# Two attention layers on one core: ten probability slots, one value block per half, shared split x tiles, a new order of steps

**Profile.** How to read it: one execution, slowest core, us unless ns; L and a number is a source line. 1 busy time by engine, 2 the same in 40 slices (tenths; PEclk the granted TensorE clock), 3 DMA queues, 4 the chain that set the end, 5 groups by cost and what they waited for, 6 DMA issues and landing times.

```text
span 763.3 us, 11000 instructions
## 1 busy us (share of the span) xinstructions
PE 678.1 (89%) x4150; PEld 470.8 (62%) x4150; DVE 342.7 (45%) x606; ACT 271.6 (36%) x512; POOL 96.6 (13%) x89
## 2 busy tenths in 40 slices
PE   3998899999999898899999898899999898888795
PEld 2765666766656666575656666575657566565363
DVE  5624551737543424436543424346552434345603
ACT  1223334343145342342244343432244343332061
POOL 5502300230010011050010002050010003000000
PEclk9889899999989999999989999999989999998787
DMA  8743110010000031010000031010000030000002
GB/s 240 188 105 123 50 52 1 20 52 2 1 1 1 0 111 52 21 52 1 1 2 0 1 110 52 20 53 1 1 1 1 1 110 11 1 11 1 0 1 69
DMA packets 22445, 29.04 MB, mean 38 GB/s; under 512 B 10979, under 2 KB 14227, under 8 KB 22400
## 3 DMA queue, kind: packets, MB, share of 16 engines
q1 hardware_dynamic: 20816, 22.57, 10.5%
q0 software_dynamic: 1584, 5.80, 2.3%
HBM read 17.16 MB, written 9.60 MB: 35 GB/s over the span
## 4 chain that ended last, share of the span: by engine, by line
issue 50%; PE 27%; DVE 10%; POOL 8%; ACT 2%; DMA 2%; POOLq 0%; SPq 0%; DVEq 0%; ACTq 0%
PE bank L1045 18%; PE bank L991 2%; POOL XL L539 2%; PE bank L1273 2%; DVE cmax L926 1%; DMA loaded_Wq<-in_Wq 1%; POOL CAS_sb L506 1%; POOL KB0L_sb L506 1%; POOL KB0H_sb L506 1%; DVE nmax L883 1%; POOL XH L542 1%; DVE PO L902 1%; DVE o L846 1%; DVE nmax L817 1%; PE bank L1121 1%
## 5 line engine op out<-in xcount | busy, mean ns | idle before, releaser
L608 ACT ACTIVATE P<-bank 128x512 f32<-128x512 f32 x80 | 45.7, 596 | 114.4 <-PE bank L1126 80.7
L680 ACT ACTIVATE PO<-bank 128x384 f32<-128x384 f32 x128 | 54.5, 497 | 47.8 <-PE bank L1045 47.5
L926 DVE TENSOR_REDUCE cmax<-bank 128x1 f32<-128x512 f32 x96 | 59.6, 680 | 24.5 <-PE bank L1045 24.5
L1273 PE MATMUL bank<-PO,X1N_sb 128*64 128x192 f32 x512 | 58.3, 368 | 0.0
L817 DVE TENSOR_REDUCE nmax<-bank 128x8 f32<-128x512 f32 x64 | 40.4, 685 | 23.6 <-PE bank L1045 23.5
L1273 PEld LDWEIGHTS bank<-PO,X1N_sb 128*64 128x64 f32 x512 | 36.2, 151 | 16.6 <-issue 9.8
L1045 PE MATMUL bank<-nmaxT,ones_sb 128*128 128x512 f32 x112 | 45.4, 405 | 0.0
L1045 PE MATMUL bank<-GS_sb,CAS_sb 96*128 96x512 f32 x96 | 37.7, 465 | 5.2 <-DVE cmax L926 4.2
L863 DVE SCALAR_TENSOR_TENSOR X_sb<-bank,bo_sb,X_sb 128x512 f32<-128x512 f32 x24 | 17.8, 749 | 53.9 <-PE bank L1045 53.9
L1045 PE MATMUL bank<-CAS_sb,GS_sb 97*128 97x384 f32 x128 | 39.1, 408 | 3.0 <-DMA CAS_sb<-cmaxT 2.3
L1045 PE MATMUL bank<-PO,V_sb 128*128 128x512 f32 x80 | 37.2, 606 | 3.8 <-ACT PO L651 2.1
(11 more groups left out here) (171 smaller groups left out, 1341.5 us busy)
## 6 DMA issues: line engine op xcount, KB each, us to landing
X_sb<-in_xT POOLq DMA_DIRECT2D x6, 768.0 KB, 4.9
out_T<-x1T SPq DMA_DIRECT2D x8, 512.0 KB, 2.9
X_sb<-in_xT SPq DMA_DIRECT2D x2, 768.0 KB, 10.5
scratch_V<-early_V SPq DMA_DIRECT2D x1, 1280.0 KB, 6.8
V_sb<-scratch_V SPq DMA_DIRECT2D x4, 320.0 KB, 3.4
GS_sb<-q1H SPq DMA_DIRECT2D x16, 64.0 KB, 2.0
out_T<-x1T SPq DMA_DIRECT2D x8, 128.0 KB, 2.9
KT<-scratch_KT SPq DMA_DIRECT2D x4, 192.0 KB, 2.7
```

Of the source, the lines that this page charges most:

```text
L608: R0.read(nc.scalar.activation(P0[:, i % SLOTS], R0.bank("sT", s, i)[:], ACT.Exp, scale=SCALE0), "sT", s, i)
L680: R1.read(nc.scalar.activation(PCA[:, n % CSLOTS], R1.bank("csT", p, kt)[:, 0:PC], ACT.Exp, scale=SCALE1), "csT", p, kt)
L926: R1.read(nc.vector.tensor_reduce(cmax2[:, m, s:s + 1], R1.bank("cmax", m, s)[:], axis=AX.X, op=ALU.max), "cmax", m, s)
L1273: last = nc.tensor.matmul(sums1[64 * i:64 * i + 64, 0:C], X1N[:, kt, head:head + 64], PCA[:, n % CSLOTS, C * i:C * i + C], start=(kt == 0) ...
```

**Starting point.**

| what | before |
| --- | --- |
| median of 3 runs | 764.3 us |
| the profiled execution | 765.18 us, span 763.3 us |
| mean granted TensorE clock | 0.942 |
| TensorE matmul busy | 678.1 us (89%) |
| VectorE busy | 342.7 us (45%) |
| ScalarE busy | 271.6 us (36%) |
| GpSimd busy | 96.6 us (13%) |

**Task.**

```python
# layer 0: 20 heads of 16
q, k, v = x @ Wq, ctx @ Wk, ctx @ Wv
x = softmax(q k^T / 4) v @ Wo + bo + x
# layer 1: 8 heads of 40; the last 4 context rows ("ca") go another way
hs   = mha(x @ Wq, enc @ Wk, enc @ Wv)
ca1  = einsum('btc,th->bch', ca, Wq_ca)[:, indices]   # channel queries
ca1  = mha(ca1, x, x)                                 # softmax over the 1024 rows
ca2  = mha(ca1 @ Wq, ca @ Wk_ca, ca @ Wv_ca)
x    = (hs + ca2) @ Wout + b_out + x
```

**Modification.** It gives P0 ten slots instead of four and moves the three value products of each half behind all ten scores; makes X1H and X1L the same memory as XH and XL; places X1N and CO over memory that only the start uses (the fill of X1N with ones moves behind the stores of the context) and P3S inside PO; lets layer 1 wait for parts of its key blocks instead of all; and reorders the step lists.

```diff
-SLOTS = 4
-ATTEND0 = ([("sT", 0), ("sT", 1), ("sT", 2), ("sT", 3)], [("sT", 4), ("sT", 5), ("pv", 0)],
-           [("sT", 6), ("sT", 7)], [("sT", 8), ("sT", 9), ("pv", 1)], [("pv", 2)])
+ATTEND0 = ([("sT", 0), ("sT", 1), ("sT", 2)], [("sT", 3), ("sT", 4)], [("sT", 5), ("sT", 6)], [("sT", 7), ("sT", 8)],
+           [("sT", 9)], [("pv", 0), ("pv", 1), ("pv", 2)])
...
...
-         ("output0", 0, 0, 1), ("output0", 0, 0, 2), ("context_done",), ("load1", 0), ("blocks1", 0), ("split1", 0, 0), ("project0", 0, 1, 0), ("project0", 0, 1, 1),
-         ("project0", 0, 1, 2), ("handover", 0, 0), ("project1", 0, 0, 0), ("maxima0", 0, 1, 0),
+         ("output0", 0, 0, 1), ("output0", 0, 0, 2), ("project0", 0, 1, 0), ("project0", 0, 1, 1),
+         ("project0", 0, 1, 2), ("context_done",), ("load1", 0), ("blocks1", 0), ("split1", 0, 0), ("maxima0", 0, 1, 0),
+         ("handover", 0, 0), ("project1", 0, 0, 0), ("maxima0", 0, 1, 1), ("project1", 0, 0, 1), ("maxima0", 0, 1, 2),
...
...
-STEADY = [("handover", 0, 1), ("load_x", 1, 0), ("load0", 1), ("blocks0", 1), ("project1", 0, 1, 0),
-          ("project1", 0, 1, 1), ("split0", 1, 0), ("project1", 0, 1, 2), ("naturals", 0, 1, 0),
+STEADY = [("handover", 0, 1), ("load_x", 1, 0), ("load0", 1), ("project1", 0, 1, 0),
+          ("project1", 0, 1, 1), ("project1", 0, 1, 2), ("split0", 1, 0), ("blocks0", 1), ("naturals", 0, 1, 0),
...
+          ("attend0", 1, 0, 0), ("output1", 0, 1, 0),
+          ("attend0", 1, 0, 1), ("channel_maxima", 0, 5), ("attend0", 1, 0, 2), ("output1", 0, 1, 1),
+          ("attend0", 1, 0, 3), ("channel_maxima", 0, 6), ("output1", 0, 1, 2),
+          ("channel_maxima", 0, 7), ("attend0", 1, 0, 4), ("channel_maxima", 0, 8), ("channel_maxima", 0, 9),
+          ("channel_maxima", 0, 10), ("channel_maxima", 0, 11), ("split0", 1, 1), ("attend0", 1, 0, 5),
...
+          ("channel_values", 0, 6), ("channel_values", 0, 7), ("project0", 1, 1, 2), ("split1", 1, 0),
+          ("maxima0", 1, 1, 0), ("channel_values", 0, 8), ("maxima0", 1, 1, 1), ("channel_values", 0, 9),
+          ("maxima0", 1, 1, 2), ("channel_values", 0, 10), ("maxima0", 1, 1, 3), ("channel_values", 0, 11),
+          ("shift0", 1, 1), ("channel_end", 0), ("tokens", 0), ("tokens_back", 0), ("attend0", 1, 1, 0),
+          ("token_scores", 0), ("attend0", 1, 1, 1), ("token_softmax", 0), ("attend0", 1, 1, 2), ("attend0", 1, 1, 3),
+          ("spread", 0), ("final", 0, 0), ("final", 0, 1), ("load1", 1), ("blocks1", 1), ("attend0", 1, 1, 4),
+          ("project1", 1, 0, 0), ("attend0", 1, 1, 5), ("project1", 1, 0, 1),
...
-        P0 = sb("P0", [P, SLOTS, HALF])
+        P0 = sb("P0", [P, PAIRS0, HALF])
...
-        X1H, X1L = sb("X1H", [P, 3, HALF], F32R), sb("X1L", [P, 2, HALF], F32R)
+        X1H, X1L = XH, XL
...
             def clear():
                 nc.gpsimd.memset(eV1[:], 0.0).then_inc(cleared_values, 1)
-                nc.gpsimd.memset(X1N[:], 1.0).then_inc(cleared_values, 1)
...
             def context_done():
                 pool.wait_ge(stored, STORES)
+                nc.gpsimd.memset(X1N[:], 1.0).then_inc(cleared_values, 1)
...
-                        if i % GROUP == 0:
-                            act.wait_ge(sums0_done, u * 4 + (i // GROUP + 1))
-                        R0.read(nc.scalar.activation(P0[:, i % SLOTS], R0.bank("sT", s, i)[:], ACT.Exp, scale=SCALE0),
+                        if i == 0:
+                            act.wait_ge(sums0_done, u * 4 + 1)
+                        R0.read(nc.scalar.activation(P0[:, i], R0.bank("sT", s, i)[:], ACT.Exp, scale=SCALE0),
...
             def maxima1(b, s, qt):
-                    pe.wait_ge(blocks1_ready, b * 7 + 7)
+                    pe.wait_ge(blocks1_ready, b * 7 + 3)
...
             def scores1(b, s, p):
                 if p == 0:
+                    pe.wait_ge(blocks1_ready, b * 7 + 6)
...
             def channel_maxima(b, part):
+                pe.wait_ge(blocks1_ready, b * 7 + 7)
```

More of the change, by code:

```diff
@@ L160, in ring1_order @@
     yield from (("fin", s, t) for s in range(2) for t in range(3))
-START = [("clear",), ("load_first",), ("keys", 0), ("split_query",), ("split0", 0, 0), ("blocks0", 0),
[5 rows of a table removed]
-         ("context_values", 3), ("store_context",), ("split_weights", 1, "W1"), ("attend0", 0, 0, 3),
[5 rows of a table removed]
-         ("maxima0", 0, 1, 3), ("naturals", 0, 0, 0), ("naturals", 0, 0, 1), ("naturals", 0, 0, 2),
[1 row of a table removed]
+START = [("clear",), ("load_first",), ("keys", 0), ("split_query",),
+         ("split0", 0, 0),
+         ("blocks0", 0), ("project0", 0, 0, 0), ("project0", 0, 0, 1), ("project0", 0, 0, 2),
+         ("values0_of", 0),
+         ("tables", 0), ("split_weights", 0, "Wo0"), ("maxima0", 0, 0, 0), ("split0", 0, 1), ("keys", 1),
+         ("maxima0", 0, 0, 1), ("context_keys",), ("maxima0", 0, 0, 2), ("maxima0", 0, 0, 3), ("shift0", 0, 0),
+         ("tokens_split",), ("context_queries",), ("context_values", 0), ("attend0", 0, 0, 0), ("attend0", 0, 0, 1),
+         ("values0_of", 1), ("attend0", 0, 0, 2), ("context_values", 1), ("attend0", 0, 0, 3), ("values0_of", 2),
+         ("context_values", 2), ("attend0", 0, 0, 4), ("values0_of", 3), ("context_values", 3), ("attend0", 0, 0, 5),
+         ("store_context",), ("split_weights", 1, "W1"), ("split_weights", 2, "W2"),
[6 rows of a table added]
          ("maxima1", 0, 0, 3), ("attend0", 0, 1, 0), ("shift1", 0, 0), ("attend0", 0, 1, 1), ("scores1", 0, 0, 0),
[2 rows of a table removed]
[2 rows of a table added]
          ("reciprocals0", 0, 1), ("normalize0", 0, 1), ("split_o0", 0, 1), ("normalize1", 0, 0), ("split_o1", 0, 0),
@@ L203 @@
           ("scores1", 0, 1, 2), ("scores1", 0, 1, 3), ("maxima0", 1, 0, 0), ("maxima0", 1, 0, 1),
[4 rows of a table removed]
[L208 to L216, removed]
@@ L217 @@
-          ("maxima0", 1, 1, 3), ("token_scores", 0), ("shift0", 1, 1), ("token_softmax", 0), ("attend0", 1, 1, 0),
-          ("spread", 0), ("final", 0, 0), ("attend0", 1, 1, 1), ("final", 0, 1), ("project1", 1, 0, 0),
[4 rows of a table removed]
[6 rows of a table added]
+          ("channel_maxima", 0, 7), ("attend0", 1, 0, 4), ("channel_maxima", 0, 8), ("channel_maxima", 0, 9),
+          ("channel_maxima", 0, 10), ("channel_maxima", 0, 11), ("split0", 1, 1), ("attend0", 1, 0, 5),
+          ("channel_shift", 0), ("reciprocals0", 1, 0), ("normalize0", 1, 0),
@@ L223 @@
+          ("channel_values", 0, 0), ("split_o0", 1, 0), ("channel_values", 0, 1), ("channel_values", 0, 2),
[5 rows of a table added]
+          ("shift0", 1, 1), ("channel_end", 0), ("tokens", 0), ("tokens_back", 0), ("attend0", 1, 1, 0),
[4 rows of a table added]
+          ("naturals", 1, 0, 1), ("naturals", 1, 0, 2), ("naturals", 1, 0, 3), ("maxima1", 1, 0, 0),
[1 row of a table added]
           ("split_o0", 1, 1), ("shift1", 1, 0), ("output0", 1, 1, 0), ("scores1", 1, 0, 0), ("output0", 1, 1, 1),
@@ L276, in layers @@
         GS = sb("GS_sb", [97, S], F32R)
-        X1N = sb("X1N_sb", [P, KT, H1 * XW + 64 - XW])
         nmaxT0, nmaxT1 = sb("nmaxT0", [P, HALF], F32R), sb("nmaxT1", [P, HALF], F32R)
-        CO = sb("CO_sb", [P, PAIRS1, C])
         KT0 = sb("KT0", [P, 2, 3, NK])
@@ L302, in layers @@
             eVW = early("VW", [3 * HT, B, F], F32R)
+        X1N = sb("X1N_sb", [P, KT, H1 * XW + 64 - XW])
+        CO = sb("CO_sb", [P, PAIRS1, C])
         KT1, TOK = sb("KT1", [P, 2, 3, NK]), sb("TOK_sb", [3 * HT, C])
@@ L310, in layers @@
         x1T = sb("x1T", [P, 3, S])
-        X1H, X1L = sb("X1H", [P, 3, HALF], F32R), sb("X1L", [P, 2, HALF], F32R)
+        X1H, X1L = XH, XL
         q1H, q1L = sb("q1H", [P, 3, HALF], F32R), sb("q1L", [P, 3, HALF], F32R)
         nmax1 = sb("nmax1", [P, QT, H1])
+        with ExitStack() as inner:
+            inner.enter_context(nc.sbuf_tensor("PO1_front", [P, (1 + PAIRS1) * HALF], F32))
+            P3S = inner.enter_context(nc.sbuf_tensor("P3S", [96, 2, HALF], F32R))
         PO = sb("PO1", [P, (3 + PAIRS1) * HALF])
@@ L329, in layers @@
         P3 = sb("P3", [CH, 2, 3, HT], F32R)
-        P3S = sb("P3S", [96, 2, HALF], F32R)
         home |= raw | const
@@ L636, in naturals @@
             def naturals(b, s, qt):
+                if isinstance(b, int) and b + s + qt == 0:
+                    act.wait_ge(cleared_values, 2)
                 R1.wait_full(act, b, "xn", s, qt)
@@ L1032, in context_done @@
                 pe.wait_ge(cleared, 5)
-                pe.wait_ge(cleared_values, 2)
                 pe.wait_ge(weights_lo, 3)
@@ L1121, in values @@
                         last = nc.tensor.matmul(R0.bank("pv", s, t)[32 * j:32 * j + 32], V0[:, 32 * p:32 * p + 32],
-                                                P0[:, p % SLOTS], start=True, stop=True)
+                                                P0[:, p], start=True, stop=True)
                     R0.filled(last, "pv", s, t)
@@ L1126, in values @@
```

(2 more changed lines are left out.)

**After the run.**

| what | before | changed |
| --- | --- | --- |
| median | 763.9 us (763.2 to 766.6, 4 runs) | 783.5 us (779.9 to 788.6, 4 runs) |
| the profiled execution, its span | 765.18 us, 763.3 us | 786.92 us, 784.9 us |
| mean granted TensorE clock | 0.942 | 0.915 |
| TensorE matmul busy | 678.1 us | 686.8 us |

A forecast was written before the change was run, and what follows sets the result against it. TensorE was taken as the bound, 678.1 us busy of a 763.3 us span. Gains of 6.5 us and losses of 5.5 us summed to -1, giving 763 us, in 755 to 772, with the granted clock left open.

The forecast's parts named there:

- the price of the clustered channel maxima: Four last channel-maxima parts standing together: about 1.5 us exposed, net 0.5 us in three rounds, a loss of 1.5 us.
- the open term: TensorE's granted clock, falling to 0.50 after the last value block and the reciprocals, about 6 us at half speed per round.
- strongest way to the slower side: Longer narrow value runs, then reciprocal wait: half-rate stretches in all eight halves, near 779 us; slower overall had chance 0.29.
- The gain from the single value block: Joining three value visits into one in eight halves removes 16 visits of about 0.2 us: 3.2 us gained.
- The two small waits: Each steady round: 0.7 us for the layer-0 shift copy, 0.4 us for the CAS build; removing both may gain 3.3 us.
- The price of the shared x tiles: The 1.48 us copy starts later; about half may show in each of four rounds and the start: 4 us lost.

**Why the prediction was wrong.**

Forecast were 763 us, within 755 to 772; measured were 783.5 us.

- **The step that failed is the price of the clustered channel maxima.** These are twelve parts in each round, each two matmuls of TensorE and two reductions of VectorE. The prediction looked only at the last four parts, 8 reductions of 0.68 us against 8 matmuls of 0.23 us, and put the loss at 0.5 us a round, 1.5 us in all. Nor does the 0.5 us come out of its own terms, 1.5 us exposed where 1.6 us of such waits were there already. Putting the parts back between other steps, with all else of the change kept, took 767.5 us: the clusters cost 16 us. Clustering them in the kernel before, and nothing else, took it from 765.0 to 783.8 us. This is the main cause of the outcome.
- **The cluster around the normalizing was left out of the price.** Parts 1 to 4 now stand around the normalizing of layer 1. VectorE works in order, so TensorE, with three banks ahead, waits up to 3.1 us for it. Moving just parts 1 and 4 brought 12 of the 16 us back (771.7 us). The other 4 us belong to the later parts, where 1.5 us were forecast.
- **The cost is more than the waits that the trace names.** All waits for channel maxima grew by 9.0 us, from 5.6 to 14.6 us. Beside them, matmuls that follow at the pace of the reductions fill more busy time, 1.00 us for two where dense ones start 0.23 us apart, and the clock was lower: half-rate time grew from 88.5 to 133.4 us in the profiled executions. Halving the length of the channel reductions, with TensorE's work in the same order, took 768.2 us though the named waits only fell to 11.6 us: what matters is whether VectorE keeps up. How the loss divides between pace and clock is shown roughly, by runs at an equal clock (next point).
- **The clock was named as the open term, but it had the wrong trigger and the smaller share.** The prediction's strongest way to the slower side was a half-rate stretch in all eight halves, brought on by the long run of narrow value products. At 779 us it came near in size. But placing these products between the scores again left the clock low (0.919 in the profiled execution) and took 789.9 us, slower still. And at a clock of 0.930 and 0.932 the changed kernel still had spans of 777.9 and 778.2 us, where the kernel before had 765.2 us at 0.931. So the near number is luck: some 13 us are lost at an equal clock, and only the further 7 to 9 us, in the two runs at 0.915 and 0.911, go with the clock.
- **The gain from the single value block came as forecast.** 3.2 us were forecast from 16 saved visits of 0.2 us; with the maxima spread, the kernel with one block took 767.5 us and the one with three visits 771.2 us, 3.7 us by the medians and 5 us by the ratios.
- **The two small waits went, as forecast.** The three for the CAS build, 1.7 us in all, and the three of 0.7 us for the layer-0 shift copy are gone from the trace, 3.8 us where 3.3 us were forecast; one wait of 0.7 us has come up elsewhere.
- **The price of the shared x tiles, 4 us, stays untested.** With maxima spread the kernel is still 0.34% slower than before although the block saves 3 to 5 us, so the rest of the change costs some 6 to 8 us net. The trace of the changed kernel has waits that fit the sharing. In each of three rounds TensorE waits 1.36 us instead of 0.32 us for the layer-0 maxima that VectorE takes right behind its part of the shared split, 0.26 us for GpSimd's part, and in the start 0.37 and 0.89 us for the split itself: 5 us together. The tiles were not separated alone, so that this is their price is only argued.

**What to carry to other kernels.**

When steps are reordered on a kernel bound by TensorE, compare for each run of steps what the consuming engine needs with what TensorE needs, and include what stands ahead of it in the consumer's own queue: here 0.68 us reductions, seven other VectorE operations and three banks made waits of 2.3 to 3.1 us. Such a place costs more than the waits that are named: matmuls which follow at the consumer's pace count as busy, and a lower clock can come on top. Where a large change bundles several ideas, the placement of one cheap step can outweigh all the others: 16 us here against 3 to 5 us for the idea in the title.

**What was not expected of the hardware.**

The clock fell though TensorE was not idle for long: in the 6 us ahead of the drop at 546 us it was busy for 5.43 us, and no single wait was over 0.4 us. The 2.33 us wait came after it, with the clock already at its lower level, and was followed by 6 us more at that level. In the kernel before, stretches of 6 us with 5.46 and 5.68 us busy went by at the full clock. The records do not show what makes the difference, and it stays open.

The changed kernel's time falls into two pairs: spans of 777.9 and 778.2 us at a mean granted clock of 0.930 and 0.932, and of 784.9 and 786.8 us at 0.915 and 0.911. The kernel before with its maxima clustered also ranges over 9 us in four runs, with clocks from 0.916 to 0.935. The kernel before ranges over 7 us in thirteen runs (761.3 to 768.2 us), with clocks from 0.936 to 0.947, and the changed kernel with its maxima spread over 3 us in ten. What decides the clock of a single run is not known.
